# First sequence's mixes reordered with the turned tanh made on TensorE, last sequence's evictions on two engines, first direct pass as one matmul per tile

## The edit

Sequence 0's front makes the key's and the value's mix first and the decay's third, two low-rank results at a time (banks FA and BB), leaves the last two mixes to ScalarE and GpSimd, and takes the turned half of the tanh from extra matmuls in place of the DMAs. Its first product is made by VectorE. In all sequences the first direct pass has its two parts side by side in `pp`, so that one matmul of 384 columns stands where two of 256 and 128 stood. For sequence 7 the second part of that product, half of the transposed keys and half of the chunk states' evictions go to VectorE, its transposed values go to bank FB, and its output is added by VectorE and stored in two halves. Most warm matmuls of the first turn are gone, and the weights are loaded in another order.

```diff
 ORDER tensor first:
-            warm6 f_norm warm2 warm8 warm4 f_lora0 f_lora1 f_m20 warm14 f_m21 f_dec1 f_dec2 f_m22 f_k0 f_k1 f_k2
-            f_m23 f_k3 f_v0 f_v1 f_v2 f_r0 f_v3 f_r1 f_r2 f_r3 f_m24""".split(),
+            f_norm warm6 f_lora1 f_lora0 f_pair1 f_m20 f_k0 f_k1 f_k2 f_k3 f_dec1 f_pair3 f_v0 f_v1 f_dec2 f_v2
+            f_v3 f_r0 f_r1 f_r2 f_r3""".split(),
 ORDER tensor last:
-            c_fk c_fr0 b_score0 c_fr1 b_score1 b_g0 b_score2 b_g1 b_g2 b_score3 b_g3 b_score4 c_fv0 b_vtok c_fv1
+            c_fk b_score0 c_fr0 b_score1 c_fr1 b_g0 b_score2 b_g1 b_g2 b_score3 b_g3 c_fv0 b_score4 b_vtok c_fv1
 ORDER vector first:
-            f_xin f_mix0 n_stats f_mix1 f_mix2 f_centre n_norm f_mix3 f_mix4""".split(),
+            f_xin f_centre f_mix1 f_mix2 f_mix0 n_stats f_centre0 n_norm""".split(),
 ORDER vector last:
-            b_step1 b_step2 b_mul0 b_mul1 b_step4 b_red1 b_mul2 b_red2 b_mul3 b_red3 b_mul4 b_step8 c_mul0
-            b_red4 c_mul1 b_gate0 b_kv b_scan b_exp b_var0 b_var1 b_root b_nrm0 b_nrm1 b_gate1 b_gn b_wo0 b_wo1
+            b_prodx b_step1 b_mul0 b_step2 b_mul1 b_red1 b_step4 b_mul2 b_red2 b_mul3 b_gate0 b_gate1 b_step8
+            c_mul0 b_red3 b_mul4 b_red4 b_ktok c_mul1 b_kvx0 b_kvx1 b_kv b_scan b_exp b_var0 b_var1 b_root
 ORDER scalar first:
-            f_norm f_lora0 f_lora1 f_dec1 f_dec2 f_k0 f_k1 f_mix1 f_v0 f_v1 f_mix2 f_r0 f_r1 f_mix3 f_mix4""".split(),
+            f_norm f_lora0 f_lora1 f_k0 f_mix3 f_k1 f_dec1 f_mix4 f_v0 f_v1 f_dec2 f_r0 f_r1""".split(),
...
 tensor:
+            def turned(b, par, n):
+                for q in range(C):
+                    for h in range(2):
+                        ins = nc.tensor.matmul(BA[64 * h:64 * h + 64, 0:L], w1_s[:, q, 64 - 64 * h:128 - 64 * h],
+                                               xmix[:, 2, q, :], start=(q == 0), stop=(q == C - 1), skip_group_check=True)
+                ins.then_inc(loraR_ready, 1)
...
+            def f_pair(j):
+                def run(b, par, n):
+                    if j == 1:
+                        loaded("w2", 16 * 8)
+                        pe.wait_ge(s_["turned_ready"], 32)
                     else:
+                        pe.wait_ge(s_["mixe_ready"], j)
+                    for two in range(2):
+                        for mix, bank in ((j, FA), (j + 1, BB)):
+                            for c in (two, two + 2):
+                                ins = rank(bank, mix, c)
+                            if two == 1:
+                                ins.then_inc(s_["m2_ready"], 1)
...
 tensor, b_score:
-                    for m, _, to in DIRECT[i]:
-                        w = {0: L, 1: L // 2, 2: L, 4: 2 * L, 8: 2 * L}[m]
-                        for c in range(C):
-                            for g in range(NG):
-                                rows = slice(32 * g, 32 * g + 32)
-                                ins = nc.tensor.matmul(groups[32 * c:32 * c + 32, g, to:to + w], hm_s[rows, rows],
-                                                       pp[rows, i % 2, at:at + w], start=True, stop=True)
-                            at += w
+                    w = (FIRST, L, 2 * L, 2 * L, 2 * L)[i]
+                    for c in range(C):
+                        for g in range(NG):
+                            rows = slice(32 * g, 32 * g + 32)
+                            ins = nc.tensor.matmul(groups[32 * c:32 * c + 32, g, 0:w], hm_s[rows, rows],
+                                                   pp[rows, i % 2, c * w:c * w + w], start=True, stop=True)
 scalar, f_lora:
+                    if first(b) and i == 1:
+                        turned(b, par, n)
+            def turned(b, par, n):
+                act.wait_ge(loraR_ready, 1)
+                nc.scalar.activation(thR[:], BA[:, 0:L], ACT.Tanh).then_inc(s_["turned_ready"], 32)
 scalar, b_kv:
-                    for r in range(RG):
+                    for r in range(1 if last(b) else RG):
 vector, f_xin of sequence 0: four pieces, the subtraction and the mix of each in turn
+                        nc.vector.tensor_tensor(sx[:, c, :], xnT[:, c, 0:L], xnT[:, c, 1:L + 1],
+                                                ALU.subtract).then_inc(sx0_ready if c < C - 1 else s_["sx_ready"], 1)
...
 vector:
+            def b_prodx(b, par, n):
+                dve.wait_ge(s_["r_ready"], 2 * b + 2)
+                dve.wait_ge(s_["k_ready"], 2 * b + 2)
+                own = pp[:, 0, 0:C * FIRST].rearrange("p (c w) -> p c w", c=C)
+                if first(b):
+                    nc.vector.tensor_tensor(own[:, :, 0:L], ru.rearrange("p (c l) -> p c l", c=C),
+                                            kT[:, :].rearrange("p (c l) -> p c l", c=C), ALU.mult)
+                r, k = (a[:, :].rearrange("p (c n two) -> p c n two", c=C, two=2) for a in (rT, kT))
+                nc.vector.tensor_tensor(own[:, :, L:FIRST], r[:, :, :, 1], k[:, :, :, 0], ALU.mult
+                                        ).then_inc(s_["p0_ready"] if first(b) else px_ready, 1)
+            def b_ktok(b, par, n):
+                dve.wait_ge(s_["ktokT_ready"], b + 1)
+                nc.vector.tensor_copy(ktok[:, 1, :], BB[:, E:2 * E]).then_inc(ktokx_ready, 1)
+            def b_kvx(t):
+                def run(b, par, n):
+                    dve.wait_ge(s_["kv_ready"], T * b + t + 1)
+                    at = t * (NC // T) + PER + 1
+                    k = min(PER, NC - at)
+                    for dst, off in ((kvs[:, :, :, :], 0), (kvodd, S)):
+                        ins = nc.vector.tensor_scalar(dst[:, :, :, at:at + k].rearrange("p d c n -> p c n d"),
+                                                      chunk_states(BB, t, k, off), pm_s[:, off // S:off // S + 1], None,
+                                                      ALU.mult)
+                    ins.then_inc(kvx_ready, 1)
 vector, c_mul:
+                    if last(b):
+                        dve.wait_ge(s_["mul_ready"], T * b + t + 1)
+                        nc.vector.tensor_tensor(outt[:, t, :], rr[:, t, :], x1[:, t, :], ALU.add).then_inc(s_["out_ready"], 1)
 sync:
-            turn(0)
...
-            store(B - 1)
+            for t in range(T):
+                sp.wait_ge(s_["out_ready"], T * (B - 1) + t + 1)
+                sp.dma_start(out[B - 1].rearrange("(t p) e -> p t e", p=P)[:, t, :], outt[:, t, :]).then_inc(s_["stored"], 16)
```

More of the change, by code:

```diff
@@ L35 @@
 NG = P // 32
+FIRST = L + L // 2
 Q = L // NG
@@ L227, in wkv_kernel @@
         half_ready = sem("half_ready")
+        px_ready, kvx_ready, ktokx_ready = (sem(n) for n in ("px_ready", "kvx_ready", "ktokx_ready"))
+        xn0_ready, sx0_ready, loraR_ready = (sem(n) for n in ("xn0_ready", "sx0_ready", "loraR_ready"))
         masks_ready = sem("masks_ready")
@@ L272, in wkv_kernel, with place, mixed_in @@
         block = ctx.enter_context(nc.Block())
+        def place(b, j):
+            return (2, 0, 1, 3, 4)[j] if first(b) else j
+        def mixed_in(b, j):
+            return BB if first(b) and j in (2, 4) else FA
         def walk(eng, steps, order):
@@ L319, in _, with load_big @@
                 sp.dma_start(w1_s[:, :, at:at + LORA], w1[:, :, i:i + LORA]).then_inc(w_loaded["w1"], 16)
[L320 to L326, removed]
+            def load_big(*pairs):
+                for n, src in pairs:
+                    sp.dma_start(big[n][:], src).then_inc(w_loaded[n], 16)
             for h in range(2):
@@ L331, in _ @@
                                  ).then_inc(w_loaded["w2"], 16)
[L332 to L336, removed]
+            load_big(("wv", wv), ("wk", wk))
+            for t in range(T):
+                for h in range(2):
+                    sp.dma_start(w2w_s[LORA * t:LORA * t + LORA, h * (E // 2):(h + 1) * (E // 2)],
+                                 second(MIXES[0], h)).then_inc(w_loaded["w2w"], 16)
+            sp.dma_start(dw1_s[:], dw1).then_inc(w_loaded["dw"], 16)
+            for t in range(T):
+                sp.dma_start(dw2_s[DEC * t:DEC * t + DEC, :], dw2).then_inc(w_loaded["dw"], 16)
             sp.wait_ge(s_["xhat_ready"], 1)
@@ L434, in run @@
                 def run(b, par, n):
-                    if first(b):
+                    if first(b) and j < 3:
                         return
@@ L446, in run @@
                 def run(b, par, n):
+                    if i == 0 and first(b):
+                        return
                     if i == 0:
@@ new lines, in f_m20 @@
+            def f_m20(b, par, n):
+                loaded("w2w", 16 * 4)
+                pe.wait_ge(s_["th_ready"], 2 * b + (2 if first(b) else 1))
+                if first(b):
+                    pe.wait_ge(s_["mixe_ready"], 1)
+                if not first(b):
+                    pe.wait_ge(s_["xnT_ready"], b + 1)
+                for c in range(C):
+                    for t in range(T):
+                        rows, to = slice(LORA * t, LORA * t + LORA), t * E + c * P
```

(89 more changed lines are left out.)

111 lines of the change are left out of this document (57 added, 54 removed).

## What the kernel has to compute

```python
xn = _ln(x, ln1_w, ln1_b)
sx = _token_shift(xn, state[:, i1])
xxx = jnp.tanh((xn + sx * maa_x) @ maa_w1).reshape(b, l, 5, 1, EXTRA_MAA)
xxx = jnp.matmul(xxx, maa_w2).reshape(b, l, 5, E)
x5 = xn[:, :, None] + sx[:, :, None] * (maa_stack + xxx)      # five mixes: k, w, v, r, g
w = jnp.exp(-jnp.exp(time_decay + jnp.tanh(x5[:, :, 1] @ decay_w1) @ decay_w2))
r, k, v = x5[:, :, 3] @ Wr.T, x5[:, :, 0] @ Wk.T, x5[:, :, 2] @ Wv.T   # then by heads
g = jax.nn.silu(x5[:, :, 4] @ Wg.T)
def step(s, rkvw):                       # scanned over the tokens, per head
    a = k_t[:, :, :, None] * v_t[:, :, None, :]
    out = jnp.einsum('bhk,bhkd->bhd', r_t, u * a + s)
    return (a + w_t[:, :, :, None] * s, out)
# head norm of out, times g, @ Wo.T, added to x; then
rr = jax.nn.sigmoid(xr @ ffn_Wr.T)
kk = jnp.square(jax.nn.relu(xk @ ffn_Wk.T))
x = x + rr * (kk @ ffn_Wv.T)
```

## Where the time went without the edit

| what | value |
|---|---|
| time, median of 3 runs | 809.02 us (806.33 to 809.77) |
| profiled execution: its own time, and its span | 808.39 us, 806.6 us |
| TensorE matmul busy | 713.7 us, 88% of the span |
| VectorE, GpSimd, ScalarE busy | 513.8, 375.2, 323.3 us |
| chain that ended last, by engine | TensorE 56%, VectorE 16%, issue 11%, ScalarE 10%, GpSimd 5% |
| granted TensorE clock, mean | 0.97 |
| TensorE busy in 50 to 80 us from the start | 17.6 of 30 us |
| TensorE busy in 740 to 760 us | 13.6 of 20 us, granted clock 0.76, then 0.55 |

### Its profile

How to read it: one execution, slowest core, us unless ns; L and a number is a source line. 1 busy time by engine, 2 the same in 40 slices (tenths; PEclk the granted TensorE clock), 3 DMA queues, 4 the chain that set the end, 5 groups by cost and what they waited for, 6 DMA issues and landing times.

```text
span 806.6 us, 18247 instructions
## 1 busy us (share of the span) xinstructions
PE 713.7 (88%) x7708; PEld 501.1 (62%) x7708; DVE 513.8 (64%) x766; ACT 323.3 (40%) x634; POOL 375.2 (47%) x224
## 2 busy tenths in 40 slices
PE   6876899997999979998899979997999978997797
PEld 5763676566674656656674656655765656745783
DVE  2848874696657775597557866586636963476540
ACT  2211654247341752327432572317433373325311
POOL 1028345573458435573357445483256634573001
PEclk9986899999999999999999999999899999999699
DMA  6910001010010101010010200101010000100000
GB/s 182 394 31 28 9 2 39 16 54 9 2 53 1 61 2 35 21 53 9 2 53 1 60 2 2 52 25 36 2 43 11 27 8 2 53 1 28 2 1 26
DMA packets 19421, 28.95 MB, mean 36 GB/s; under 512 B 5904, under 2 KB 11920, under 8 KB 18320
## 3 DMA queue, kind: packets, MB, share of 16 engines
q1 hardware_dynamic: 19344, 27.80, 10.8%
HBM read 18.35 MB, written 4.19 MB: 28 GB/s over the span
## 4 chain that ended last, share of the span: by engine, by line
PE 56%; DVE 16%; issue 11%; ACT 10%; POOL 5%; DMA 1%; SPq 0%; POOLq 0%; DVEq 0%; ACTq 0%
PE FB L545 14%; PE BAB L754 7%; PE FA L772 6%; PE FB L553 6%; PE FA L793 5%; PE BAB L671 3%; POOL pp L472 3%; ACT half L971 3%; DVE kvs L1238 2%; PE FA L806 2%; DVE half L1206 2%; PE FA L610 2%; ACT pp L958 2%; PE FB L585 2%; PE BAB L731 2%
## 5 line engine op out<-in xcount | busy, mean ns | idle before, releaser
L472 POOL TENSOR_TENSOR pp<-rT,kT 128x2048 f32<-128x2048 f32 (+1 forms) x32 | 108.6, 3403 | 44.9 <-DVE rT L1142 44.9
L439 POOL TENSOR_TENSOR mixes<-mixes 128x1024 f32<-128x1024 f32 x28 | 67.4, 2405 | 124.7 <-ACT mixes L895 124.7
L545 PE MATMUL FB<-mixes,wk_s 128*128 128x256 f32 x256 | 63.0, 401 | 6.9 <-POOL mixes L441 3.5
L441 POOL TENSOR_TENSOR mixes<-mixes,xnT 128x1024 f32<-128x1024 f32 x28 | 67.4, 2408 | 2.2
L1222 DVE TENSOR_REDUCE half<-half 128x256 f32<-128x2048 f32 (+2 forms) x32 | 64.5, 2014 | 0.5
L545 PE MATMUL FB<-mixes,wv_s 128*128 128x256 f32 x256 | 60.8, 381 | 3.1 <-POOL mixes L441 3.0
L488 POOL TENSOR_TENSOR acc<-acc,half 128x512 f32<-128x512 f32 x32 | 41.1, 1284 | 47.6 <-DVE half L1222 46.3
L545 PE MATMUL FB<-mixes,wg_s 128*128 128x256 f32 x256 | 62.2, 392 | 0.0
L772 PE MATMUL FA<-wide,fk_s 128*128 128x256 f32 x256 | 57.2, 381 | 3.7 <-DVE wide L1354 2.4
L545 PEld LDWEIGHTS FB<-mixes,wk_s 128*128 128x128 f32 x256 | 49.7, 199 | 16.6 <-issue 4.7
L545 PEld LDWEIGHTS FB<-mixes,wg_s 128*128 128x128 f32 x256 | 48.5, 195 | 18.3 <-issue 12.5
(11 more groups left out here) (136 smaller groups left out, 1342.9 us busy)
## 6 DMA issues: line engine op xcount, KB each, us to landing
pp<-x SPq DMA_DIRECT2D x8, 512.0 KB, 4.0
xt<-x SPq DMA_DIRECT2D x8, 512.0 KB, 3.7
vp<-vT SPq DMA_DIRECT2D x128, 32.0 KB, 1.9
out<-wide SPq DMA_DIRECT2D x8, 512.0 KB, 3.0
wk_s<-wk SPq DMA_DIRECT2D x1, 1024.0 KB, 4.9
wv_s<-wv SPq DMA_DIRECT2D x1, 1024.0 KB, 6.9
thR<-thB SPq DMA_DIRECT2D x16, 64.0 KB, 2.0
wr_s<-wr SPq DMA_DIRECT2D x1, 1024.0 KB, 7.2
```

Of the source, the lines that this page charges most:

```text
L439: nc.gpsimd.tensor_tensor(slot, slot, sx, ALU.mult).then_inc(s_["mixm_ready"], 1)
L441: nc.gpsimd.tensor_tensor(slot, slot, xnT[:, :, 1:L + 1], ALU.add).then_inc(s_["mix_ready"], 1)
L472: ins = nc.gpsimd.tensor_tensor(pp[:, i % 2, 0:size].rearrange("p (n i j) -> p n i j", i=m, j=m), spread(r.unsqueeze(3), 3, m), spread(k.u ...
L545: ins = nc.tensor.matmul(dst[:, c * L:(c + 1) * L], weight[:, q, c * P:(c + 1) * P], src[:, q, :], start=(q == 0), stop=(q == C - 1))
```

## Timing with the edit

The kernel now needs 1.4% less time.

The changed kernel takes 796.5 us (median of 4 runs, 794.43 to 797.85); the kernel before took 807.9 us in the runs beside them (806.33 to 809.77). The ratio is 0.9856 with a 95% interval of 0.9821 to 0.9890: faster by 1.44%, some 11.6 us. The profiled execution took 795.61 us, its span is 793.8 us.

What follows compares the result with a forecast made beforehand. TensorE was taken to bound the kernel in the middle, with the change acting mostly on the chain of waits at the two ends. The terms 5 + 4 + 1 + 1 = 11 us gave 798 us, between 791 and 804.5 us.

Steps and rivals of the forecast that it cites:

- The start, about 5 us: First sequence: turned tanh from TensorE, key's projection at about 24 us, receptance's about 3 us earlier, products on VectorE; about 5 us.
- The product on VectorE: At the start, GpSimd's two products of 2.34 and 1.89 us become two on VectorE, about 2 us together.
- The end, about 4 us up to the scan: Last sequence: evictions on two engines, and values' copies no longer waiting for the last direct pass; about 4 us together.
- Two engines for the evictions: At the end, ScalarE evicts from 737.55 to 741.3 us while VectorE waits 5.63 us; two engines should need half.
- The last addition and store, about 1 us: At the end, the 1.26 us addition moves from GpSimd to VectorE and the last store is half as large; about 1 us.
- One microsecond for the merged matmuls: First direct pass, all eight sequences: 1.28 us becomes about 0.95; at most 2.6 us on the busiest engine, 1 counted.
- The clock as the way to the other side: First projections and last turn: without warm matmuls clock stays at 1.2 GHz, both gains eaten, 811 us; chance of slower 0.04.

## Afterwards

### Why the prediction was right, and one term of it left open

The forecast was 798 us in a range of 791 to 804.5; 796.5 us were measured. Main cause: the chain of waits at the two ends of the pipeline became shorter. In the traces the stretch up to the first product of sequence 1, the second of the eight (GpSimd's first multiplication of receptance and key), fell from 143.47 to 137.46 us, and the stretch from sequence 7's first product to the end from 106.37 to 101.25. With the last turn put back as it was, the kernel took 803.74 us, by the ratio 5.2 us less than before the change (3.2 to 7.2), so each end makes about half of the gain.

- *The start, about 5 us.* The steps were to make the turned half of the tanh on TensorE and not wait for its copy by DMA, and to give the first product to VectorE. Right, step by step. The key's projection was expected at 24 us and started at 23.60 (30.55 before); the matmuls put between the projections were expected to leave 3 us of that, and the receptance's projection ended 2.9 us earlier; the product was expected to take 2 us on VectorE and took 1.82 (4.24 on GpSimd). The first score, TensorE's sum over that product, came 5.4 us earlier, the second sequence's first product 6.0 (4.6 and 6.1 in two other executions of the same start). The turned tanh is the link on which all of it hangs: with the DMA copy put back alone, the second sequence's first product came at 143.67 us, as late as before. The wait cost 3.2 us, and another 2 us went to the granted clock of 0.50 to which TensorE fell during it, in that one execution. With the product put back on GpSimd alone the trace gives 2.0 us lost between the last copy and the score. The two sum to more than the gain; the change also puts the decay's matmuls and a second low-rank pair between the projections, which the traces show but no run took out.
- *The product on VectorE.* The Trainium skill, GPSIMD Engine Reference, section 3.1, gives a ratio of 1.96 between GpSimd and VectorE for an elementwise operation on two float32 tensors. The trace agrees: 2.34 us on GpSimd and 1.22 on VectorE for the same 128x1024 product, a ratio of 1.92. It is not the same everywhere: in the later turns this multiplication takes GpSimd 2.9 to 3.7 us.
- *The end, about 4 us up to the scan.* Right in size: 42.33 us from the last sequence's first product to the scan over its chunks became 38.50, 3.8 us less. The split between its two causes had not been priced: with the evictions put back on ScalarE alone 39.89 us were measured, so the second engine is worth 1.4 us and the rest, 2.4 us, came from what stands ahead of it. Of that 0.36 us is the merged matmul: with it, and the last turn otherwise as before, the stretch was 41.97 us. For the rest there are only the two traces: with the values' transposes in a bank of their own, eight feed-forward matmuls run ahead of the last score and not between it and those transposes, so TensorE needs 5.5 us from that score's end to the end of the keys' transposes (9.0 before), while the score itself ends 1.4 us later after the first product; and with the keys copied in halves the first eviction follows the keys' transposes after 1.9 us (2.3 before). No run separates these.
- *Two engines for the evictions.* The Trainium skill, TensorEngine Tiling (Array Packing), section PSUM Bottleneck, advises ScalarE and VectorE together for emptying PSUM. The trace agrees: the eight evictions took 2.46 us in place of 3.82, which is more than the half that was expected. VectorE's wait of 5.63 us before the change, read in the forecast as a wait for the evictions, had 1.8 us in it before the first of them.
- *The last addition and store, about 1 us.* Right: from the last gate's multiplication to the end of the span there are 3.9 us (793.8 - 789.92), 5.3 before (806.6 - 801.30). Other traces agree: 5.2 to 5.3 us in two with the old ending, 3.8 to 3.9 in four with the new one. The whole stretch from the scan to the end fell by 1.3 us, but that stretch varies by more than that among the three traces with the old ending (61.7 to 65.0 us, at granted clocks of 0.91 to 0.87).
- *One microsecond for the merged matmuls.* Neither shown nor refuted by the times. The step was that time saved on the busiest engine counts in part: 1 us of 2.6. A score takes 0.35 us less of TensorE (1.28 and 0.93 us). With the merge alone the kernel took 807.97 us against 808.29 (ratio 1.0001, 0.9968 to 1.0033), an interval that holds no gain as well as 1 us. The traces show where it counts and where not. In the last turn the stretch up to the scan became 0.36 us shorter, in two executions that have nothing else new there. In the middle next to nothing came of it: the fourth turn, at the full granted clock, lasted 91.85 to 91.88 us in four executions and 91.91 before, although TensorE was busy in it for 0.3 us less, so the saving became more idle time of TensorE.
- *The clock as the way to the other side.* The strongest rival was that with most warm matmuls gone the granted clock stays low through the first projections and the thinner last turn. In the first turn it did fall, to 0.88 and 0.78 between 20 and 30 us, and the key's projection took 8.83 us; in another execution of the same first turn it held at 1.00 and took 7.14. The forecast had it eat both gains (811 us), and that size was far too large: it cost 1.6 us at the first score and nothing that could be seen at the next sequence's first product. In the last turn the clock fell as it had before the change: 0.90 in the mean from the scan to the end, 0.87 before.

### What to carry to other kernels

Where a pipeline fills and drains, a wait in the chain can count in full, so a copy that costs little bandwidth but stands alone in the chain (here 4.5 to 5.2 us for 128 KB) is worth replacing with more work on the engine that would wait for it. In the steady middle a saving on the busiest engine need not count: here 0.3 us less of TensorE left a turn within 0.1 us of its length. Look at the length of a turn, not at busy time. Compare landmarks of the trace when single executions differ by as much as the change is worth.

### What the runs showed of the hardware that had not been expected

- The six middle turns took 553.7 to 561.9 us in six traces of kernels that have the same program there. In the eight traces turns at a granted clock of 1.00 lasted 91.6 to 93.8 us and turns at 0.95 to 0.96 lasted 92.9 to 97.5, mostly over 93.5; the fall of the clock comes in some executions and not in others, without a change in the program of that stretch.
- A wait of TensorE can cost more than its length: with the copy by DMA put back the low-rank pair started 3.2 us later and the first score 5.2 us, since the matmuls between them ran longer, the granted clock having fallen to 0.50 (one execution).
